# An adaptive-layernorm block on one core: GpSimd's split of hxl placed ahead of its stores, the batch loop written out, the last pair dense over all experts, the leftover tiles picked from the other pairs

## The chip, the cores and the metric

The chip is a Trainium2. The kernel runs on one of its cores, and the metric is the time of one execution on the device in microseconds; a comparison goes by the median of the runs. The core has five engines with queues of their own: TensorE (PE, whose weight loads the profile keeps apart as PEld), VectorE (DVE), ScalarE (ACT), GpSimd (POOL) and SyncE (SP), which only issues transfers. Each engine works through its own list of instructions in order; semaphores join the lists.

## The reference, cut to what matters

```python
mod = (silu(c) @ wmod).reshape(8, 6, 1, 256)      # sa, ca, ga, sb, cb, gb; |ga|, |gb| at least 0.25
h = layernorm(x) * (1 + ca) + sa                  # x: 8 batches, 2048 tokens, 256 channels
q, k, v = rotary(h @ wq.T), rotary(h @ wk.T), h @ wv.T
x = x + ga * (softmax(q @ k.T / 16) @ v) @ wo.T   # attention over 2048 keys, one head
h = layernorm(x) * (1 + cb) + sb
e = argmax(softmax(relu(h @ w1 + b1) @ w2 + b2))  # one expert of eight for each token
x = x + gb * (h @ expert_W[e] + expert_b[e])
```

## The kernel before, in words

**Pairs and stages.** The 2048 tokens of a batch are taken 256 at a time: a pair of two tiles of 128 rows, eight pairs to a batch, 64 in all. A step of the program works on four pairs at once. Stage A normalizes and modulates a pair of the next batch (pair n + 8) and projects its k, q and v; stage B attends for pair n; stage C takes pair n - 1 through the second layernorm and the router; stage D multiplies tokens by their experts. Stage A is missing in the last batch. Large products are made of values split into a high and a low part, three matmuls in place of one: ScalarE makes the high part (`pth`, `hxh`, `qh`) and VectorE or GpSimd subtracts it for the low part (`ptl`, `hxl`, `ql`).

**Attention in a step.** TensorE scores 2048 keys in four banks `S`, VectorE takes the row maximum, ScalarE writes the exponentials `prob` (line 719), TensorE transposes them into two banks `W` (line 1424, `turn_prob`), ScalarE copies a bank to `pth` (727, `prob_high`), VectorE subtracts it to get `ptl` (996), and TensorE weighs the values with both (1438, `weigh`). This happens four times for each of the two tiles. Between the first two transposes and the first `weigh` TensorE does the projections of stage A (`project_k`, `project_q`, `project_v`: 36 matmuls at line 1347, from `hxh` and `hxl`); in the last batch two blocks of scores stand there.

**Routing and experts.** Stage C ends in `route` (VectorE picks the expert of each token) and `rank` (each token gets a slot behind those of the same expert). A token's row (z, the normalized value; x, the value so far; the gate; its number in the output) is scattered by GpSimd, at line 585, to its slot in `expert_rows`, a ring in DRAM with a part for each expert. As soon as an expert has 128 rows they are a full tile: VectorE picks two tiles in each step (`pick`), SyncE loads them into `taken_rows` with the expert's bias in `y`, TensorE multiplies, VectorE adds the bias (1133), GpSimd multiplies by the gate and adds x (563 and 565, `gate_rows`) and stores the 128 rows to their places (572, `store_rows`). Experts run six pairs behind. `keep_x1` (754) is ScalarE's copy of a pair's x into `row`, from which the scatter takes it; it waits until the scatter of the pair before has landed.

**GpSimd's order.** In a step GpSimd does the rstd of stage C, the rotary additions of the next keys and queries, `ql`, the rstd of stage A, `hidl`, then the gates and stores of both expert tiles, the two scatters, and last `hxl` for the next projection (`low_a`, 530):

```python
if g.D:
    for u in range(FULL):
        gate_rows(g, u)
        store_rows(g, u)
if g.C:
    scatter(g.nC, g.bC)
if g.A:
    low_a(g.nA + 1)
```

**Loops.** All engines run the same `walk`: the steps of batch 0, a loop over batches 1 to 6, and batch 7. In each batch the first two and the last step are written out and the steps between them are an inner loop (in batch 0 the first two and the last three). So the program holds each form of a step once, and jumps back at the end of a batch (line 111) and of an inner step (106).

**The end.** After the last step the last pair goes through stage C alone: layernorm, router, `route`, `rank`, scatter. Three late tiles are picked ahead of that (`LEFT`) and sixteen behind it (`LAST`, in two rounds of eight, `pick_last`), nineteen in all, among them tiles that are not full. SyncE loads each (a load of the rows and one of the bias), TensorE transposes and multiplies it (`late_turn`, 1488; `late_expert`), VectorE does the rest (1272, 1274, 1276, the last of them adding x), and GpSimd stores it (638).

Of the kernel before, what the change touches and what calls it, by code (L numbers as in the profile page):

```python
# [22 lines left out]

# [7 lines left out]
F32R = mybir.dt.float32r  # L31
# [6 lines left out]
P = 128  # L38
# [11 lines left out]
SPARE = 3 * P  # L50
# [3 lines left out]
LEFT = 3  # L54
LAST = 16
LEVELS = (TOKENS - (BATCH * PAIRS - LAG) * FULL * P - LEFT * P) // P
KEEP = SEQ
ROW = 3 * DIM + 4
DEEP = 7
# [6 lines left out]
assert SURE * PAIR - (FULL - 1) * P > EXPERTS * (P - 1) and SURE * PAIR - (LEFT - 1) * P > EXPERTS * (P - 1)  # L66
assert LEVELS * P == (SURE + 1) * PAIR - LEFT * P and LAST >= (LEVELS * P + EXPERTS * (P - 1)) // P

# [13 lines left out]
class Stages:  # L82


    def __init__(self, b, i, b_like, i_like):
# [8 lines left out]
        self.pick = LAG - 1 <= n_like < BATCH * PAIRS  # L94
# [6 lines left out]
def walk(eng, step):  # L101
# [9 lines left out]
    with eng.Fori(1, BATCH - 1) as b:  # L111
        batch(b, 1, 2, 1)
    batch(BATCH - 1, BATCH - 1, 2, 1)
# [14 lines left out]
def adaln_block(nc, x, wq, wk, wv, wo, w1, b1, w2, b2, expert_W, expert_b, c, wmod, cos_t, sin_t, out):  # L128
    ctx = ExitStack()
    with ctx:  # L130
# [9 lines left out]
        def dram(name, shape, dt=F32):  # L140
# [18 lines left out]
        w2h, w2l = (sb(s, [P, EXPERTS], F32R) for s in ("w2h", "w2l"))  # L159
# [40 lines left out]
        slot_f, slot = sb("slot_f", [P, 2]), sb("slot", [P, 2], I32)  # L200

        taken = sb("taken", [P, LEFT, EXPERTS])
        pending = sb("pending", [P, LEFT, EXPERTS])
        top = sb("top", [P, 2, 8])
        chosen = turned_x[:, :, :, :].rearrange("p a c t -> p (a c t)")[:, 0:8 * LEVELS * EXPERTS].rearrange(
            "p (k f) -> p k f", k=8)
        marks = turned_x[:, :, :, :].rearrange("p a c t -> p (a c t)")[:, 0:LEFT * LEFT * EXPERTS].rearrange(
            "p (k f) -> p k f", k=LEFT)
# [6 lines left out]
        chosen_now = sb("chosen_now", [P, LEFT, EXPERTS])  # L215
        chosen_e = sb("chosen_e", [P, EXPERTS])
        level, pending_all = in_over(0, LEVELS, EXPERTS), in_over(72, LEVELS, EXPERTS)
        code = sb("code", [P, 2, 8])
        tile_at, tile_expert = sb("tile_at", [P, LEFT], I32), sb("tile_expert", [P, LEFT], I32)
        last_at, last_expert = (in_over(144 + 16 * k, 2, 8).bitcast(I32) for k in range(2))  # L220
        lowest, full_lap = in_over(176, 1, EXPERTS)[:, 0, :], in_over(184, 1, EXPERTS)[:, 0, :]
        begin_i = in_over(192, LEFT, EXPERTS).bitcast(I32)
# [52 lines left out]
        stored = [sem(f"stored{u}") for u in range(FULL)]  # L275
        late_in, late_bias, late_stored = ([sem(f"{name}{u}") for u in range(DEEP)]
# [17 lines left out]
        CONSTS = 10  # L294
        Q_SCALE = float(DIM) ** -0.5
        x_tok, out_tok = x.rearrange("b s d -> (b s) d"), out
        Z, X, G, ID = slice(0, DIM), slice(DIM, 2 * DIM), slice(2 * DIM, 3 * DIM), slice(3 * DIM, 3 * DIM + 1)

# [9 lines left out]
        LATE = LEFT + LAST  # L308
# [8 lines left out]
        def _(sp):  # L317
# [164 lines left out]
            sp.wait_ge(picked, BATCH * PAIRS - LAG + 1)  # L482
            for u in range(2):
                sp.wait_ge(scattered[u], 16 * (BATCH * PAIRS - 1))
            for j in range(LEFT):
                load_late(j, tile_at[0:1, j:j + 1], tile_expert[0:1, j:j + 1])
            sp.wait_ge(p_turned, 2 * KB * BATCH * PAIRS)
            for u in range(2):
                sp.wait_ge(scattered[u], 16 * BATCH * PAIRS)
            for j in range(LAST):  # L490
                sp.wait_ge(picked_last, j // 8 + 1)
                load_late(LEFT + j, last_at[0:1, j // 8, j % 8:j % 8 + 1], last_expert[0:1, j // 8, j % 8:j % 8 + 1])

            for u in range(FULL):
                sp.wait_ge(stored[u], 16 * (BATCH * PAIRS - LAG))
            for j in range(DEEP):
                sp.wait_ge(late_stored[j], 16 * len(range(j, LATE, DEEP)))

        @block.gpsimd
        def _(pool):  # L500
# [10 lines left out]
            pool.iota(begin_i[:, :, :], [[UNIT * P, LEFT], [1, EXPERTS]], base=WHOLE, channel_multiplier=0  # L511
# [94 lines left out]
            def step(g):  # L606
# [1109 lines left out]
```

## Time and profile before

| | |
|---|---|
| time, median of 3 runs | 2557.23 us (2549.68 to 2561.05) |
| profiled execution | 2558.14 us, span 2556.4 us |
| TensorE busy | 2335.6 us, 91% of the span, 16804 matmuls |
| VectorE busy | 1796.2 us, 70% |
| ScalarE busy | 1025.1 us, 40% |
| GpSimd busy | 975.8 us, 38% |
| mean granted TensorE clock | 0.969 |
| transfers | 239.28 MB, 94 GB/s over the span |

The time is what one execution took on the device. The span runs from the first instruction in the trace of the profiled execution to the last. The share of an engine is its busy time over the span, so an average over the start, the batches and the end, which have different limits. The granted clock is the share of TensorE's full clock that it was given.

### The profile page before, as it was taken

To read this page: it belongs to the slowest core of one execution; us is meant where nothing else is said; L and a number is where in the kernel's file an instruction comes from. 1 tells how busy PE (TensorE), PEld (TensorE's weight loads), DVE (VectorE), ACT (ScalarE), POOL (GpSimd) and SP (SyncE) were. 2 spreads that over 40 slices of the span, in tenths; PEclk is the share of its full clock that TensorE was granted. 3 is DMA by queue.
4 is the path that set the end of the run, shared out by engine and by line. 5 is a ranking of instruction groups with operands and counts; after the bars stand their busy time and mean duration, and the time that the engine had idled before them with its cause. 6 is when DMAs were issued, how large, how long until landed. Compare 5 with 4: busy or idle time off the path is not lost.

```text
span 2556.4 us, 56319 instructions
## 1 busy us (share of the span) xinstructions
PE 2335.6 (91%) x16804; PEld 2153.2 (84%) x16804; DVE 1796.2 (70%) x4734; ACT 1025.1 (40%) x2268; POOL 975.8 (38%) x1096
## 2 busy tenths in 40 slices
PE   7899989999999998999989998999989999998974
PEld 6799988888888888888888888888888888888864
DVE  7766777777777777677776777777776777755556
ACT  2444444343443444343443344333344343533321
POOL 4323254344444344334434334344344344422223
PEclk9999999999999999999999999999999999999986
DMA  6211232232232233233232232232232233222226
GB/s 214 65 67 60 68 114 84 83 107 95 75 112 93 78 99 100 72 107 98 76 107 88 77 104 95 79 108 90 80 105 91 75 107 97 68 81 82 78 79 184
DMA packets 139264, 239.28 MB, mean 94 GB/s; under 512 B 16225, under 2 KB 91617, under 8 KB 139089
## 3 DMA queue, kind: packets, MB, share of 16 engines
q1 hardware_dynamic: 114304, 154.13, 20.3%
q0 software_dynamic: 16720, 68.31, 6.9%
q10 hardware_dynamic: 8064, 14.68, 1.5%
q8 instruction: 88, 1.44, 0.2%
q14 instruction: 88, 0.71, 0.1%
HBM read 148.80 MB, written 88.26 MB: 93 GB/s over the span
## 4 chain that ended last, share of the span: by engine, by line
PE 60%; POOL 14%; issue 11%; DVE 7%; ACT 3%; DMA 2%; SPq 1%; POOLq 1%; ACTq 0%; DVEq 0%
PE S L1347 29%; PE O L1438 19%; PE W L1424 6%; POOL y L565 3%; POOL y L563 3%; POOL out_rows L572 3%; PE M L1347 3%; POOL expert_rows L585 3%; POOL hxl L530 2%; DVE xa L923 1%; ACT pth L727 1%; PE M L1355 1%; DMA expert_rows<-row,slot 1%; PE S L1488 1%; DVE y L1133 1%
## 5 line engine op out<-in xcount | busy, mean ns | idle before, releaser
L1438 PE MATMUL O<-vh,pth 128*128 128x256 f32 x2048 | 591.2, 289 | 23.2 <-DVE ptl L996 23.2
L1438 PE MATMUL O<-vh,ptl 128*128 128x256 f32 x2048 | 579.6, 283 | 0.0
L1438 PE MATMUL O<-vl,pth 128*128 128x256 f32 x2048 | 578.9, 283 | 0.0
L727 ACT ACTIVATE pth<-W 128x512 fp32r<-128x512 f32 x512 | 291.1, 595 | 566.9 <-PE W L1424 561.1
L996 DVE TENSOR_TENSOR ptl<-W,pth 128x512 fp32r<-128x512 f32 x512 | 337.0, 684 | 194.3 <-ACT pth L727 193.6
L985 DVE TENSOR_REDUCE bank_max<-S 128x1 f32<-128x512 f32 x512 | 342.3, 684 | 142.4 <-PE S L1347 142.3
L1347 PE MATMUL S<-kh,qh 128*128 128x512 f32 x1024 | 427.8, 418 | 7.2 <-DVE y L1133 4.1
L1438 PEld LDWEIGHTS O<-vh,pth 128*128 128x128 f32 x2048 | 391.3, 191 | 33.5 <-DVE ptl L996 27.5
L1347 PE MATMUL S<-kh,ql 128*128 128x512 f32 x1024 | 406.0, 396 | 0.0
L1347 PE MATMUL S<-kl,qh 128*128 128x512 f32 x1024 | 405.3, 396 | 0.0
L719 ACT ACTIVATE prob<-S,neg_max 128x512 f32<-128x512 f32 x512 | 344.8, 686 | 147.2 <-DVE neg_max L991 130.0
L1438 PEld LDWEIGHTS O<-vl,pth 128*128 128x128 f32 x2048 | 391.1, 191 | 6.5
L1438 PEld LDWEIGHTS O<-vh,ptl 128*128 128x128 f32 x2048 | 390.2, 191 | 0.0
L1424 PE MATMUL W<-ident,prob 128*128 128x128 f32 x2048 | 299.6, 279 | 27.5 <-ACT prob L719 13.7
L1424 PEld LDWEIGHTS W<-ident,prob 128*128 128x128 f32 x2048 | 235.5, 143 | 32.1 <-issue 29.4
L953 DVE TENSOR_TENSOR turned_x<-S,cs 128x512 f32<-128x512 f32 x240 | 154.1, 684 | 116.8 <-PE S L1347 112.7
L530 POOL TENSOR_TENSOR ql<-q_in,qh 128x512 fp32r<-128x512 f32 x65 | 87.5, 1346 | 383.1 <-ACT qh L696 380.1
L1347 PEld LDWEIGHTS S<-kh,qh 128*128 128x128 f32 x1024 | 192.9, 188 | 46.2 <-issue 7.2
L1347 PEld LDWEIGHTS S<-kh,ql 128*128 128x128 f32 x1024 | 192.5, 188 | 45.8
L1347 PEld LDWEIGHTS S<-kl,qh 128*128 128x128 f32 x1024 | 194.1, 190 | 35.0
L563 POOL TENSOR_TENSOR y<-y,taken_rows 128x256 f32<-128x256 f32 x116 | 86.0, 741 | 305.1 <-DVE y L1133 303.3
L666 ACT ACTIVATE hmod<-M,colA 128x256 f32<-128x256 f32 x122 | 62.2, 559 | 262.5 <-PE M L1355 262.5
(261 smaller groups left out, 4713.8 us busy)
## 6 DMA issues: line engine op xcount, KB each, us to landing
taken_rows<-expert_rows SPq DMA_DIRECT2D x116, 386.0 KB, 3.3
q_in<-q_rotated SPq DMA_DIRECT2D x64, 256.0 KB
x<-in_x SPq DMA_DIRECT2D x64, 256.0 KB, 2.8
xa<-in_x SPq DMA_DIRECT2D x61, 256.0 KB
y<-in_expert_b SPq DMA_DIRECT2D x116, 128.0 KB, 3.3
q_rotated<-q_rot ACTq DMA_DIRECT2D x56, 256.0 KB, 2.3
cs<-cos_table SPq DMA_DIRECT2D x61, 128.0 KB, 2.5
cs<-sin_table SPq DMA_DIRECT2D x61, 128.0 KB, 2.6
```

The source lines that it names most:

```text
L530: pool.tensor_tensor(low, whole, high.bitcast(F32), ALU.subtract).then_inc(low_sem, 1)
L563: pool.tensor_tensor(y[:, u, :], y[:, u, :], taken_rows[:, u, G], ALU.mult).then_inc(d_gated, 1)
L565: pool.tensor_tensor(y[:, u, :], y[:, u, :], taken_rows[:, u, X], ALU.add).then_inc(d_done, 1)
L572: pool.indirect_dma_start(out_tok, bass.IndirectOffsetOnAxis(ap=taken_rows[:, u, ID].bitcast(I32), axis=0), y[:, u, :], None).then_inc(sto ...
L719: act.activation(prob[:, k * BANK:(k + 1) * BANK], S[k][:, :], ACT.Exp, bias=neg_max[:, u:u + 1], accum_out=bank_sum[:, u, k:k + 1]).then_ ...
L727: act.activation(pth[:, k % 2, :], W[k % 2][:, :], ACT.Copy).then_inc(p_high, 1)
L953: last = dve.tensor_tensor(r[:, :, :], half, table, ALU.mult)
L985: dve.tensor_reduce(bank_max[:, u, k:k + 1], S[k][:, :], AX_X, ALU.max).then_inc(maxed, 1)
L996: dve.tensor_tensor(ptl[:, k % 2, :], W[k % 2][:, :], pth[:, k % 2, :].bitcast(F32), ALU.subtract).then_inc(p_low, 1)
L1347: last = pe.matmul(out_, l_, r_, start=k == 0, stop=k == n - 1)
L1424: last = pe.transpose(W[k % 2][:, j * P:(j + 1) * P], prob[:, at:at + P], ident[:, :])
L1438: last = pe.matmul(O[:, 0:DIM], l_[:, k % 2, js], r_[:, t, :], start=(k == 0 and j == 0 and l_ is pth and r_ is vh), stop=(k == KB - 1 and ...
```

## The change

In the words of the code: GpSimd multiplies both expert tiles by their gates, adds x to both, scatters, makes `hxl`, and then stores both tiles (`step` and `gate_rows`). ScalarE's `keep_x1` stands behind the first two `pth` copies of a step in place of ahead of them. The loop over batches 1 to 6 becomes one that is unrolled when the program is built; the inner loops stay. The program then lists 8490 TensorE rows where it listed 3741. The router's second product takes four matmuls of up to 16 columns in place of six of 8, and `route` has one more VectorE operation to add the two halves.

The last pair is no longer scattered. Its tokens are multiplied by all eight experts (`dense`: four rounds, two tiles, six matmuls of 512 columns each), and VectorE keeps of each product what the token's expert gives (`dense_out`, `cand` as the mask); its bias is gathered on GpSimd, and SyncE stores the pair. The leftover tiles, now 17 (`LAST`) with `LEFT` gone, come from the other 63 pairs, so that they are picked during the last step (`levels`, `candidates`, `pick_last(0)`) and behind it (`pick_last(1)`, `pick_last(2)`). A late tile may hold rows that were stored before; they are sent to spare rows (`outside`, a comparison and a predicated copy). GpSimd adds x to a late tile (`add_late`) and stores the tile before it.

```diff
@@ walk
-    with eng.Fori(1, BATCH - 1) as b:
-        batch(b, 1, 2, 1)
-    batch(BATCH - 1, BATCH - 1, 2, 1)
+    for b in range(1, BATCH):
+        batch(b, b, 2, 1)
@@ SyncE, behind the last step
-            for j in range(LEFT):
-                load_late(j, tile_at[0:1, j:j + 1], tile_expert[0:1, j:j + 1])
-            sp.wait_ge(p_turned, 2 * KB * BATCH * PAIRS)
-            for u in range(2):
-                sp.wait_ge(scattered[u], 16 * BATCH * PAIRS)
             for j in range(LAST):
                 sp.wait_ge(picked_last, j // 8 + 1)
-                load_late(LEFT + j, last_at[0:1, j // 8, j % 8:j % 8 + 1], last_expert[0:1, j // 8, j % 8:j % 8 + 1])
+                if j == 5:
+                    sp.wait_ge(p_turned, 2 * KB * BATCH * PAIRS)
+                load_late(j, last_at[0:1, j // 8, j % 8:j % 8 + 1], last_expert[0:1, j // 8, j % 8:j % 8 + 1])
+            sp.wait_ge(final_done, 1)
+            sp.dma_start(token_rows(out_tok, BATCH * PAIRS - 1), y_final[:, :, :]).then_inc(final_stored, 16)
@@ GpSimd
-            def gate_rows(g, u):
+            def gate_rows(g):
+                for u in range(FULL):
+                    pool.wait_ge(rows_in[u], 16 * (g.nD + 1))
+                    pool.wait_ge(d_y, FULL * g.nD + u + 1)
+                    pool.tensor_tensor(y[:, u, :], y[:, u, :], taken_rows[:, u, G], ALU.mult).then_inc(d_gated, 1)
+                for u in range(FULL):
+                    pool.wait_ge(d_gated, FULL * g.nD + u + 1)
+                    pool.tensor_tensor(y[:, u, :], y[:, u, :], taken_rows[:, u, X], ALU.add).then_inc(d_done, 1)
...
                 if g.D:
-                    for u in range(FULL):
-                        gate_rows(g, u)
-                        store_rows(g, u)
+                    gate_rows(g)
                 if g.C:
                     scatter(g.nC, g.bC)
                 if g.A:
                     low_a(g.nA + 1)
+                if g.D:
+                    for u in range(FULL):
+                        store_rows(g, u)
...
+            for j in range(LAST):
+                add_late(j)
+                if j > 0:
+                    store_late(j - 1)
+                if j == ROUTED:
+                    for u in range(2):
+                        pool.wait_ge(final_expert, 1)
+                        pool.indirect_dma_start(y_final[:, u, :], None, expert_b,
+                                                bass.IndirectOffsetOnAxis(ap=slot[:, u:u + 1], axis=0)
+                                                ).then_inc(final_bias, 16)
+            store_late(LAST - 1)
@@ ScalarE, step
-                if g.C:
-                    keep_x1(g.nC)
                 if g.B:
                     prob_high(g.n, 0, 0)
                     prob_high(g.n, 0, 1)
+                if g.C:
+                    keep_x1(g.nC)
@@ VectorE, route, late tiles and dense_out
+                dve.tensor_tensor(logits[:, :, :], logits[:, :, :], sums[:, :, EXPERTS:], ALU.add).then_inc(routed, 1)
...
+                chain(dve.tensor_scalar(outside[:, j % 3:j % 3 + 1], rows[:, RANKED:RANKED + 1],
+                                        first_code[:, of, at:at + 1], None, ALU.is_lt))
+                dve.copy_predicated(rows[:, ID].bitcast(I32), outside[:, j % 3:j % 3 + 1], spare_i[:, j % DEEP:j % DEEP + 1])
...
-                dve.wait_ge(d_gated, FIRST_LATE + j + 1)
-                dve.tensor_tensor(y_, y_, rows[:, X], ALU.add).then_inc(d_done, 1)
...
+                        dve.scalar_tensor_tensor(out=y_final[:, u, :], in0=dense_sum[u][:, k * DIM:(k + 1) * DIM],
+                                                 scalar=cand[:, u, e:e + 1], in1=y_final[:, u, :], op0=ALU.mult,
+                                                 op1=ALU.add).then_inc(dense_kept[u], 1)
@@ VectorE, step and behind it
+                if not g.ahead:
+                    levels()
                 if g.C:
                     rank(g.nC)
                 if g.B:
                     prob_low(g.n, 1, 3)
+                if not g.ahead:
+                    candidates()
+                    pick_last(0)
...
             moments_c(final.nC)
-            apply_c(final.nC, final.bC)
+            pick_last(1)
+            pick_last(2)
+            apply_final()
@@ TensorE, router_logits and dense
-                    last = product(M[:, u * EXPERTS:(u + 1) * EXPERTS],
-                                   [((hidh[:, us], hidl[:, us]), (w2h[:, :], w2l[:, :]))])
+                    at = 2 * EXPERTS * u
+                    pe.matmul(M[:, at:at + 2 * EXPERTS], hidh[:, us], w2hl[:, :], start=True, stop=False)
+                    last = pe.matmul(M[:, at:at + EXPERTS], hidl[:, us], w2h, start=False, stop=True)
...
+                    for k, ((l_, r_), ch) in enumerate(itertools.product(((hxh, weh), (hxh, wel), (hxl, weh)), range(CH))):
+                        last = pe.matmul(dense_sum[u][:, :], l_[:, ch, us], r_[:, 2 * r:2 * r + 2, ch, :],
+                                         start=k == 0, stop=k == 3 * CH - 1)
```

GpSimd in the last step of a batch with stage A, before: the list from `hidl` on, with both tiles of `y`.

```order
L530 TENSOR_TENSOR hidl<-hmod,hidh 128x256
L530 TENSOR_TENSOR kl<-k_stage,kh 128x2x512
L563 TENSOR_TENSOR y<-y,taken_rows 128x256
L565 TENSOR_TENSOR y<-y,taken_rows 128x256
L572 DMA out_rows<-y,taken_rows 16768x256
L563 TENSOR_TENSOR y<-y,taken_rows 128x256
L565 TENSOR_TENSOR y<-y,taken_rows 128x256
L572 DMA out_rows<-y,taken_rows 16768x256
L585 DMA expert_rows<-row,slot 16384x772 x2
L530 TENSOR_TENSOR hxl<-hmod,hxh 128x512
```

The same place now (a count at a row's end says that the row stands so many times):

```order
L532 TENSOR_TENSOR hidl<-hmod,hidh 128x256
L532 TENSOR_TENSOR kl<-k_stage,kh 128x2x512
L566 TENSOR_TENSOR y<-y,taken_rows 128x256 x2
L569 TENSOR_TENSOR y<-y,taken_rows 128x256 x2
L589 DMA expert_rows<-row,slot 16384x772 x2
L532 TENSOR_TENSOR hxl<-hmod,hxh 128x512
L576 DMA out_rows<-y,taken_rows 17280x256 x2
```

Both stores have moved from between the `y` operations to behind `hxl`; `hxl` still stands behind the two scatters. The inner steps have the same order.

ScalarE in the last step of the last batch, before: from the exponentials of the first tile to those of the second.

```order
L719 ACTIVATE prob,bank_sum<-S,neg_max 128x512 x4
L754 ACTIVATE row<-x 128x2x256
L727 ACTIVATE pth<-W 128x512 x4
L672 ACTIVATE hxh<-M 128x512
```

The same place now:

```order
L736 ACTIVATE prob,bank_sum<-S,neg_max 128x512 x4
L744 ACTIVATE pth<-W 128x512 x2
L771 ACTIVATE row<-x 128x2x256
L744 ACTIVATE pth<-W 128x512 x2
L689 ACTIVATE hxh<-M 128x512
```

The copy of `row` has moved behind two of the four `pth`; so it stands in every step.

## Rows read from the trace of the kernel before

In a list of waits a row names the engine and line that waited and what released it, then the total in us, how many times, and the longest in us. In a timeline a row has the start and the duration in us, engine, line, operation, output and inputs; brackets at its end hold the engine's idle time ahead of it and what ended that. In the windows a row has the stretch and its length in us, the busy us of TensorE, its weight loads, VectorE, ScalarE and GpSimd with their instructions, the granted clock, the share of the DMA engines and GB/s. In the chain a row has the start, the duration and the work. Times are from the start of the span.

**Rows 1.** Waits of TensorE, from 324 to 2200 us.

```profile
PE S L1347 <- POOL hxl L530: 93.5, 44, 4.1
PE W L1424 <- issue: 13.6, 6, 2.7
PE W L1424 <- ACT prob L719: 9.9, 6, 2.5
PE S L1347 <- DVE y L1133: 4.1, 7, 0.6
```

**Rows 2.** Windows: these 44 waits, a pair, batch 0, a last-batch pair.

```profile
324.73:2162.56 1837.83, 1719.14 (x12528) 1592.36 (x12528) 1325.02 (x3493) 760.15 (x1686) 743.54 (x829) 0.98 0.29 92
1093.40:1130.73 37.33, 35.26 (x261) 32.70 (x262) 26.67 (x72) 14.86 (x34) 14.53 (x17) 1.00 0.29 92
95.70:324.73 229.03, 229.03 (x1685) 211.99 (x1684) 158.49 (x414) 97.52 (x220) 67.78 (x78) 1.00 0.19 63
2380.02:2414.07 34.05, 31.98 (x222) 29.41 (x221) 20.27 (x60) 12.99 (x31) 9.68 (x11) 0.95 0.23 77
```

**Rows 3.** Timeline of GpSimd in one pair, from 1119 us.

```profile
1119.98 0.73 POOL L563 TENSOR_TENSOR y<-y,taken_rows 128x256 f32<-128x256 f32 x1 [5.51 <-DVE y L1133]
...
1122.33 1.06 POOL L572 DMA_INDIRECT out_rows<-y,taken_rows  x1 [0.81 <-POOL y L565]
...
1125.77 1.01 POOL L572 DMA_INDIRECT out_rows<-y,taken_rows  x1 [0.78 <-POOL y L565]
1127.08 0.96 POOL L585 DMA_INDIRECT expert_rows<-row,slot  x1 [0.30 <-issue]
1128.34 0.96 POOL L585 DMA_INDIRECT expert_rows<-row,slot  x1 [0.30 <-issue]
1129.33 1.27 POOL L530 TENSOR_TENSOR hxl<-hmod,hxh 128x512 fp32r<-128x512 f32 x1
```

**Rows 4.** Timeline of all engines, the same pair, 1124 to 1135 us.

```profile
1124.69 0.63 ACT L672 ACTIVATE hxh<-hmod 128x512 fp32r<-128x512 f32 x1
...
1126.19 0.18 DVE L1104 MAX8 top<-pending 128x8 f32<-128x16 f32 x1 [0.23 <-issue]
...
1127.63 1.03 PE L1424 MATMUL W<-ident,prob 128*128 128x128 f32 x8
...
1129.66 0.97 DVE L918 TENSOR_SCALAR rstdC<-mvC 128x2 f32<-128x2 f32 x1
...
1132.55 1.29 DVE L953 TENSOR_TENSOR turned_x<-S,cs 128x512 f32<-128x512 f32 x2 [1.92 <-PE S L1347]
...
1133.76 1.28 DVE L996 TENSOR_TENSOR ptl<-W,pth 128x512 fp32r<-128x512 f32 x2
```

**Rows 5.** The chain that ended last, 1110 to 1137 us.

```profile
1115.37 0.56 PE M L1347 x6
...
1130.73 4.54 PE S L1347 x36
```

**Rows 6.** Waits of TensorE, from 2200 to 2474.4 us.

```profile
PE O L1438 <- DVE ptl L996: 23.2, 10, 4.8
```

**Rows 7.** Timeline of ScalarE, one pair of the last batch.

```profile
2380.20 0.63 ACT L754 ACTIVATE row<-x 128x512 f32<-128x512 f32 x1 [2.72 <-DMA expert_rows<-row,slot]
2380.74 1.06 ACT L727 ACTIVATE pth<-W 128x512 fp32r<-128x512 f32 x2
```

**Rows 8.** Waits of TensorE, from 2474.4 us, the last attention matmul's end.

```profile
PE S L1488 <- DMA k_stage<-expert_rows: 26.8, 15, 10.6
PE M L1355 <- DVE row L1033: 9.5, 1, 9.5
```

**Rows 9.** Timeline of SyncE, first and last of 32 issues for sixteen tiles.

```profile
2508.09 0.33 SPq L471 DMA_DIRECT2D k_stage<-expert_rows  x1
...
2543.98 0.33 SPq L475 DMA_DIRECT2D v_stage<-in_expert_b  x1
```

**Rows 10.** Timeline of GpSimd, the last store.

```profile
2551.62 0.96 POOL L638 DMA_INDIRECT out_rows<-v_stage,k_stage  x1 [0.32 <-DVE v_stage L1276]
```

More of the change, by code:

```diff
@@ L496, in _ @@
             for j in range(DEEP):
[L497 removed]
+                sp.wait_ge(late_stored[j], 16 * len(range(j, LAST, DEEP)))
         @block.gpsimd
@@ L1186, in _, with levels @@
             split_v(0, 1)
+            flat = level[:, :, :].rearrange("p l e -> p (l e)")
+            shift = turned_x[:, :, :, :].rearrange("p a c t -> p (a c t)")[:, 0:LEVELS * EXPERTS].rearrange(
+                "p (l e) -> p l e", l=LEVELS)
+            def levels():
+                dve.wait_ge(k_split_g, 2 * BATCH)
+                dve.wait_ge(pick_step, PICK * (BATCH * PAIRS - LAG))
+                for k in range(LEVELS):
+                    last = dve.tensor_scalar(level[:, k, :], taken[:, 0, :], float(k * UNIT * P), None, ALU.add)
+                chain(last)
@@ L1251, in step @@
                 if g.pick:
-                    pick(g.nC, g.nP, FULL if g.ahead else LEFT, g.nA + 1 if g.A else 0)
+                    pick(g.nC, g.nP, FULL, g.nA + 1 if g.A else 0)
                 if g.B:
@@ new lines, in apply_final @@
+            def apply_final():
+                for u in range(2):
+                    dve.wait_ge(scattered[u], 16 * final.nC)
+                dve.wait_ge(c_turned, final.nC)
+                for u in range(2):
+                    last = dve.scalar_tensor_tensor(out=row[:, u, Z], in0=x1[:, u, :], scalar=mvC[:, u, 0:1],
+                                                    in1=cb_row[:, :], op0=ALU.subtract, op1=ALU.mult)
+                last.then_inc(c_scaled, 1)
+                dve.wait_ge(c_rstd, final.nC + 1)
+                dve.wait_ge(c_scaled, final.nC + 1)
+                for u in range(2):
+                    last = dve.scalar_tensor_tensor(out=row[:, u, Z], in0=row[:, u, Z], scalar=rstdC[:, u:u + 1],
+                                                    in1=sb_row[:, :], op0=ALU.mult, op1=ALU.add)
+                last.then_inc(c_z, 1)
@@ L1311, in _ @@
+            pick_last(2)
+            apply_final()
+            late_low(0)
             low_c(final.nC)
-            late(range(LEFT))
-            route(final.nC)
-            dve.wait_ge(pick_step, PICK * (BATCH * PAIRS - LAG + 1))
-            for k in range(LEVELS):
-                last = dve.tensor_scalar(level[:, k, :], taken[:, 0, :], float(k * UNIT * P), None, ALU.add)
-            chain(last)
-            rank(final.nC)
-            sizes = M[:, 2 * EXPERTS:3 * EXPERTS]
-            dve.tensor_tensor(lowest, sizes, below[:, :], ALU.add)
```

258 lines of the change are left out of this document (147 added, 111 removed).

## The prediction

> **What bounds the kernel now.** I read the waits of TensorE first, over the stretch in which it projects the next batch while it attends in this one. It waits in four places there and no others [rows 1]: 93.5 us in 44 waits for `hxl` of GpSimd, 13.6 and 9.9 us at the start of a batch, and 4.1 us for VectorE's `y`. The windows say the rest: from the first to the last of these 44 waits TensorE is busy 1719.1 of 1837.8 us [rows 2], 12528 matmuls, which is 48 pairs of 261. So TensorE is the bound, and what a pair costs is its matmuls plus one hole. An undisturbed pair takes 37.33 us with 35.26 busy at a granted clock of 1.00 [rows 2]; 48 of them would be busy 1692.5, so another 26.7 us of the 1719.1 is work at the lower of the two clock levels (0.98 granted on average, 1.2 instead of 2.4 GHz for a while); it falls after some of the holes.
>
> Then I read what fills the hole. In one pair's timeline GpSimd does four `y` operations of 0.73 to 0.75 us, two stores of `out_rows`, two scatters of `expert_rows`, and only then `hxl`, which ends at 1130.60 [rows 3]. TensorE's transposes end at 1128.66 and ScalarE's `hxh`, from which `hxl` is made, at 1125.32 [rows 4]; the projections start at 1130.73 [rows 5]. The hole of 2.07 us is GpSimd's order and nothing else.
>
> In the last batch the place is another one: 23.2 us in ten waits for `ptl` [rows 6]. There ScalarE waits 2.72 us for the scatter's landing to copy `row`, and makes `pth` behind that copy [rows 7]; `ptl` is made from `pth`. A pair takes 34.05 us there, 31.98 busy at 0.95 of the clock [rows 2].
>
> Behind the last pair TensorE is mostly waiting: 9.5 us for VectorE's `row`, 26.8 us for late tiles' rows [rows 8]; SyncE issues the second sixteen tiles' loads from 2508.09 to 2544.3 [rows 9], and the last store starts at 2551.62 [rows 10].
>
> **The change, part by part.**
>
> `hxl` ahead of the stores. Both stores leave `hxl`'s way (1.06 and 1.01 us and the idle 0.81 and 0.78 ahead of them, less one such idle time that now stands ahead of the scatters) [rows 3]. From the first `y` at 1119.98: four `y` operations to 1123.1, 0.8 idle, two scatters with 0.3 between them to 1126.1, `hxl` to 1127.4. That is 1.3 us before TensorE asks (1128.66), and `hxh` is there by 1125.32. So all 93.5 us go. What becomes late instead are the stores: they end near 1130.5 instead of 1126.8. Behind them on GpSimd stands `rstdC`, which has the time (VectorE hands it over at 1130.63 now); on SyncE the next pair's row loads wait for the stores' landing, with the load of `x1` behind them, both needed more than 10 us later. These I cost at nothing; uncovered, a late load would cost its lateness once a pair.
>
> VectorE may take some of it back. TensorE needs the first `ptl` when the projections end; now that is 1135.27 (1130.73 and 4.54 us of matmuls [rows 5]) and `ptl`, two in 1.28 from 1133.76, is ready at 1134.40, 0.87 early. With the hole gone, `turned_x` could start at 1128.66 + 1.82 = 1130.48 and VectorE must be free by then. Its last operation ahead of that, `rstdC`, took 0.97 from 1129.66 and ended just behind `hxl` [rows 3, 4]; an operation as small, `top`, takes 0.18. So the margin is 0.6 + 0.87 = 1.5 us a pair. Against it stands what GpSimd's moved work holds VectorE up: at least nothing, at most `hxl` (1.27) and both stores (2.07), a wait of 0 to 1.84 us in 43 pairs, 0 to 79 us. The nearest row, `rstdC`, was held 0.8, which fits into the margin; I take 0.2 a pair, 8.6 us, for this and for `y`, on which TensorE waits already at batch starts.
>
> The Trainium skill ("SBUF — State Buffer", Who interferes with whom) says that a VectorE instruction with two SBUF inputs and a GpSimd instruction that reads SBUF exclude each other for their whole length. The held `rstdC` fits that kind of rule. By it the moved `hxl` would stop the choosing operations that start at 1126.19 for up to 1.27 us; that alone would leave the sum as it is, and with the stores it gives the first rival below.
>
> The batch loop written out. The 13.6 + 9.9 = 23.5 us at batch starts [rows 1] lie at the jump back of the outer loop; the inner loop's jumps leave no such wait. Without the jump they go. What stays at a batch start is the split of the next keys on VectorE and GpSimd: 0.7 us at each of seven, 4.9 back (bounds 0 and the 4.7 us a start that it costs now).
>
> `pth` ahead of the copy of `row`. In the last batch the exponentials end at 2377.5 (the 2.72 idle begins there [rows 7]) and the first two `pth` can follow at once, 3.2 us sooner than 2380.74, for a hole of 2.07. Eight of the ten waits, 22.2 us, go. Bounds: 0 to 23.2. In the other batches the projections hid this copy; its own wait is then hidden behind `pth`.
>
> The clock. No hole, no lower clock: the 26.7 us, and 1.7 us a pair in the last batch (0.05 of 34.05), 13.6 for eight. Between 95.70 and 324.73 TensorE was busy without a hole and the clock was 1.00 throughout [rows 2]; bounds 0 to 40.3, taken whole.
>
> Two router matmuls fewer in each pair: the six take 0.56 us [rows 5], so 0.19 a pair, 12 us if it all counted. But `route` has one operation more on VectorE (0.2), and the pairs with experts then wait for `y`. I take the 12 pairs without experts or without projections, 2.5 us.
>
> The last pair and the late tiles. VectorE gets ten small operations ahead of `rank` in the last pair (0.8 us on the path) and some sixteen behind it. `row`'s wait of 9.5 us loses the scatter's landing and gains two more rounds of choosing, about 1.2 us each: even. The saving is that rows are loaded from the end of the attention on and the second route (to 2508) is off the path. What then sets the pace is GpSimd: a late tile now costs an add (0.73), an idle time (0.8) and a store (1.06), 2.6 us, and seventeen of them 44.4, with two gathers of 1.26 (a scatter's 0.96 and 0.3). From a first add near 2492 this ends at 2539; the last store adds 1.8, and from its end to the span's end it is 3.8 as now (2552.58 to 2556.4): 2545. TensorE gets 48 matmuls of 512 columns, 0.25 us each by the 36 of half that width in 4.54 [rows 5], 12 us, or 24 at the lower clock level, and with its seventeen tiles comes to about the same. Stalls between the engines bring me to 2547, a gain of 9; bounds +25 (SyncE's 2.24 us a tile alone) and -15.
>
> **Sum**, against the profiled execution's 2558.1 (span 2556.4 and 1.7 around it, 0.9 above the median): 93.5 + 23.5 + 22.2 + 26.7 + 13.6 = 179.5 off; 8.6 + 4.9 + 0.8 = 14.3 back; 2.5 and 9 off. 176.7 in all: 2381 us. The 0.9 is far below the spread of the three runs shown, so 2381 stands for the median too.
>
> **Rivals.**
> (1) VectorE becomes late: `hxl` and one store both hold it, 2.3 us against the margin of 1.5, so 0.8 a pair on `ptl`. For it: the held `rstdC`, VectorE busy 26.7 of 37.3 us with the order fixed. Against: it idles 1.92 us ahead of `turned_x` now [rows 4]. 43 x 0.8 = 34 instead of 8.6: 2406.
> (2) The clock keeps falling, since short holes stay (0.6 us for `y` at batch starts, the route's 0.2): the 40 us stay. Against: even a hole of 2.07 us leaves the clock at 1.00 in most pairs [rows 2]. 2421.
> (3) The tail grows: dense products, GpSimd's adds and VectorE's two operations more per tile hinder each other, and TensorE stays at the lower clock, where the dense products take 24 us instead of 12. Then 2547 becomes 2567: 2401.
> (4) Slower than before: written out, the code holds 8490 TensorE rows instead of 3741, and a stall like the one at the jump back, 4.7 us, comes with new code. It decides when 40 of the 56 pairs of the later batches have one (189 / 4.7): 2570 and more. Against: the pairs outside the inner loop show no wait of the kind except at the jump [rows 1].
> (5) The order does nothing, because `hxl` waits for something else that ends as late: 93.5 and most of the 26.7 stay, 2381 + 85 + 25 = 2491. Against: [rows 3, 4] leave nothing else.
>
> **How the numbers follow.** Forecast 0.74, rivals in order 0.12, 0.05, 0.05, 0.02, 0.02. The forecast's own spread is the bounds of the tail and of the 0.2 a pair: 2350 to 2405. With rivals 1 to 3 the range that holds 8 in 10 is 2345 to 2420. A measurement of this kernel tells about 0.5% from no change; all but rival 4 are faster by more: faster 0.97, same 0.01, slower 0.02.
>
> **What would show it.** Right: no wait of TensorE on `hxl`; pairs 35.3 us apart with a clock of 1.00; no wait at batch starts above 1 us; the last batch's pairs near 30.3; `hxl` a microsecond before the transposes end; the end 70 to 75 us behind the last attention matmul. Wrong: waits of TensorE for `ptl` or `y` in each pair (rival 1), clock below 1.00 inside batches (2), more than 85 us behind the last attention matmul (3), idle times for which nothing is named, in pairs outside the inner loop (4).

## The result and the profile after

The changed kernel takes 2364.78 us (median of 4 runs, 2364.49 to 2366.72) against 2558.35 of the kernel before: a ratio of 0.925 with a 95% interval of 0.9228 to 0.9273. That is 193.6 us off where the forecast had 176.7 off, 16 us below the forecast's 2381 and inside its range.

The waits of TensorE from 324 us to the end of the last attention matmul (us in total, times, longest), where before there were [rows 1] and [rows 6]:

```profile
PE S L1434 <- DVE y L1151: 12.9, 49, 0.5
PE O L1525 <- DVE ptl L1011: 9.5, 9, 2.6
PE M L1558 <- DVE hot L1084: 3.3, 7, 0.5
```

The wait for `hxl` is gone, and so are both waits for ScalarE at batch starts. What is left is short, but for one wait of 2.6 us in the last step. The windows, with the columns of [rows 2]: from the last pair of batch 0 to the end of batch 6, one pair, batch 0, one pair of the last batch.

```profile
316.50:2057.00 1740.50, 1718.81 (x12757) 1597.88 (x12757) 1337.23 (x3645) 783.82 (x1742) 767.23 (x856) 1.00 0.31 100
1136.64:1171.59 34.95, 34.72 (x263) 32.38 (x260) 25.98 (x74) 14.92 (x35) 14.42 (x18) 1.00 0.30 97
97.50:316.46 218.96, 218.96 (x1618) 202.96 (x1616) 153.01 (x396) 92.80 (x210) 61.66 (x70) 1.00 0.18 62
2177.60:2207.50 29.90, 29.90 (x221) 27.68 (x220) 20.58 (x62) 12.89 (x31) 9.53 (x11) 1.00 0.32 98
```

A pair takes 34.95 us where it took 37.33 [rows 2], 2.38 less, though the hole read in the trace was only 2.07. The granted clock is 1.00 in all four stretches. GpSimd in the same pair, beside [rows 3]:

```profile
1163.17 1.42 POOL L566 TENSOR_TENSOR y<-y,taken_rows 128x256 f32<-128x256 f32 x2 [5.48 <-DVE y L1151]
1164.55 1.44 POOL L569 TENSOR_TENSOR y<-y,taken_rows 128x256 f32<-128x256 f32 x2
1166.16 1.06 POOL L589 DMA_INDIRECT expert_rows<-row,slot  x1 [0.17 <-issue]
1167.53 0.96 POOL L589 DMA_INDIRECT expert_rows<-row,slot  x1 [0.30 <-issue]
1168.58 1.29 POOL L532 TENSOR_TENSOR hxl<-hmod,hxh 128x512 fp32r<-128x512 f32 x1
1170.03 0.98 POOL L576 DMA_INDIRECT out_rows<-y,taken_rows  x1 [0.15 <-issue]
```

`hxl` ends 6.7 us behind the first `y` in place of 10.6, at 1169.87; the projections start at 1171.59, so it is 1.7 us early. Behind the last attention matmul (72.6 us in place of 82.0) the window and TensorE's longest waits, beside [rows 8]:

```profile
2292.40:2365.00 72.60, 40.11 (x199) 32.99 (x198) 41.79 (x144) 7.81 (x20) 35.41 (x41) 0.74 0.58 173
```

```profile
PE O L1755 <- DVE xa L1384: 8.9, 3, 6.3
PE M L1442 <- DVE row L1361: 6.7, 1, 6.7
PE S L1576 <- DMA k_stage<-expert_rows: 2.0, 2, 1.3
```

The wait for late rows, 26.8 us before, is down to 2.0; GpSimd is busy for less than half of this stretch.

### The profile page after: what moved, and what is told of

It is laid out like the page before. It is cut to its first block, busy times and chain, and to the rows that moved or that the text cites. A ratio compares the mean times of both kernels' runs of the same rounds, so it can differ in the third digit from the quotient of the medians.

```text
span 2365.0 us, 54471 instructions
## 1 busy us (share of the span) xinstructions
PE 2277.8 (96%) x16695; PEld 2108.0 (89%) x16695; DVE 1769.9 (75%) x4824; ACT 1018.7 (43%) x2265; POOL 977.9 (41%) x1112
## 4 chain that ended last, share of the span: by engine, by line
PE 80%; DVE 12%; issue 3%; ACT 3%; DMA 1%; POOL 0%; DVEq 0%; POOLq 0%; ACTq 0%; SPq 0%
PE S L1434 38%; PE O L1525 26%; PE W L1511 8%; PE M L1442 2%; PE M L1434 2%; ACT pth L744 1%; DVE ptl L1011 1%; PE S L1576 1%; DVE xa L938 1%; DVE kl L989 1%; DVE bank_max L1000 1%; DVE y L1151 1%; DVE turned_x L968 1%; PE M L1549 1%; PE S L1595 1%
## 5 line engine op out<-in xcount | busy, mean ns | idle before, releaser
L1525 PEld LDWEIGHTS O<-vh,ptl 128*128 128x128 f32 x2048 | 385.4, 188 | 0.0
L1511 PE MATMUL W<-ident,prob 128*128 128x128 f32 x2048 | 290.2, 274 | 3.1 <-ACT prob L736 3.1
```

The lines of the kernel that those rows point to most:

```text
L1511: last = pe.transpose(W[k % 2][:, j * P:(j + 1) * P], prob[:, at:at + P], ident[:, :])
L1525: last = pe.matmul(O[:, 0:DIM], l_[:, k % 2, js], r_[:, t, :], start=(k == 0 and j == 0 and l_ is pth and r_ is vh), stop=(k == KB - 1 and ...
```

## The experiments

The first four add parts of the change to the kernel before, the next four take parts out of the changed kernel or move them, three try the end and a wait that is left, and the last is a version of its own. Times are medians, each ratio against the kernel before on the same chip with its 95% interval.

| run | us | ratio |
|---|---|---|
| before + GpSimd's order | 2403.5 | 0.9386 (0.9358 to 0.9414) |
| before + loop written out | 2549.3 | 0.9960 (0.9947 to 0.9973) |
| before + row's copy later | 2523.9 | 0.9864 (0.9835 to 0.9892) |
| before + all three | 2370.1 | 0.9262 (0.9235 to 0.9288) |
| changed, hxl behind one store | 2393.8 | 0.9364 (0.9338 to 0.9390) |
| changed, hxl behind both stores | 2414.1 | 0.9445 (0.9419 to 0.9471) |
| changed, loop as a loop | 2387.9 | 0.9339 (0.9313 to 0.9366) |
| changed, row's copy as before | 2364.6 | 0.9248 (0.9222 to 0.9275) |
| changed, GpSimd's late add twice | 2370.4 | 0.9264 (0.9229 to 0.9299) |
| changed, dense rounds later | 2359.6 | 0.9227 (0.9192 to 0.9263) |
| changed, first y ahead of xa | 2349.0 | 0.9179 (0.9144 to 0.9214) |
| version with four edits | 2342.1 | 0.9168 (0.9155 to 0.9181) |

**GpSimd's order alone.**

```diff
-                    for u in range(FULL):
-                        gate_rows(g, u)
-                        store_rows(g, u)
+                    gate_rows(g)
...
                     low_a(g.nA + 1)
+                if g.D:
+                    for u in range(FULL):
+                        store_rows(g, u)
```

> The kernel before with GpSimd's new order alone (gates, x added, scatters, hxl, then the two stores); loops, row's copy, router and end are as before. Theory (GpSimd's order makes the hole ahead of the projections): no wait of TensorE for hxl is left, a pair takes 35.0 to 35.3 us in place of 37.33, and the lower clock is gone but behind the jumps back and in the last batch; 44 holes of 2.1 to 2.35 us and 13.6 us of the clock, so 2435 to 2452 us. Rival (VectorE becomes late, 0.8 us a pair on ptl): 2470 to 2480 with waits for ptl in each pair. Rival (the order does nothing): 2550 to 2560 with the wait for hxl still there.

It took 2403.5, 154.0 us off and 32 better than the theory's best. The waits of TensorE in it, to the end of the attention:

```profile
PE W L1427 <- ACT prob L722: 18.1, 8, 3.5
PE W L1427 <- issue: 6.3, 5, 2.0
PE S L1350 <- DVE y L1136: 4.1, 7, 0.6
PE O L1441 <- DVE ptl L999: 3.1, 4, 1.2
```

The two waits at batch starts stay, as expected. But `ptl`, 23.2 us before [rows 6], is down to 3.1, and that was to be the copy's doing. ScalarE's waits in the last batch tell why: before, the copy waited for the scatter's landing eight times,

```profile
ACT row L754 <- DMA expert_rows<-row,slot: 27.6, 8, 5.5
```

and in this run the only wait of the copy in that stretch is for VectorE:

```profile
ACT row L757 <- DVE x L1012: 1.4, 1, 1.4
```

With the stores behind them the scatters are issued sooner and land in time. An ordinary pair of this run (TensorE's work is as before; the trace before lacks the records of a few of its matmuls, so [rows 2] counts 261):

```profile
1043.07:1078.07 35.00, 35.00 (x265) 32.66 (x262) 25.90 (x73) 14.87 (x35) 14.41 (x18) 1.00 0.31 98
```

That is 2.33 us less than 37.33 [rows 2], for a hole of 2.07. The 48 pairs from the first of the 44 holes to the last take 1725.2 us in place of 1837.8 [rows 2], 112.6 less, of which 44 times 2.33 are 102.5. From the last projections to the end of the attention it is 273.3 in place of 309.8 us, 36.5 less; the copy alone gives 33.6 (below). The two stretches make 149 of the 154.4 us by which the profiled span is shorter.

**The batch loop written out, alone.**

```diff
-    with eng.Fori(1, BATCH - 1) as b:
-        batch(b, 1, 2, 1)
-    batch(BATCH - 1, BATCH - 1, 2, 1)
+    for b in range(1, BATCH):
+        batch(b, b, 2, 1)
```

> The kernel before with the batch loop written out and nothing else changed. Theory (ScalarE's jump back of the outer loop makes the two waits at the next batch start): the waits for prob and those with no releaser at batch starts go, 23.5 us, with the lower clock behind them, about 17 us, less up to 5 us for the next keys' split: 2517 to 2535 us, with the 44 waits for hxl unchanged. Rival (new code stalls as the jump did, wherever it is met for the first time): 2555 us or more, with idle times for which nothing is named in written-out pairs.

It took 2549.3: 8 us off, a miss by 14 us or more, though both waits for ScalarE are gone. The wait for `hxl`, up to 2200 us:

```profile
PE S L1346 <- POOL hxl L529: 115.7, 49, 4.7
```

It was 93.5 us in 44 waits [rows 1] and is now 115.7 in 49. At a batch start the jump had stood side by side with the late `hxl` and covered it; without the jump the same time shows as five more waits for `hxl`.

**The copy of row behind the first two pth, alone.**

```diff
-                if g.C:
-                    keep_x1(g.nC)
                 if g.B:
                     prob_high(g.n, 0, 0)
                     prob_high(g.n, 0, 1)
+                if g.C:
+                    keep_x1(g.nC)
```

> The kernel before with ScalarE's copy of row placed behind the first two pth and nothing else changed. Theory (in the last batch pth waits behind a copy that waits for the scatter): eight waits for ptl of the last batch go, 20 to 22 us, and the lower clock behind them, up to 13.6: 2520 to 2537 us; the other batches stay at 37.33 us a pair. Rival (the copy's wait only moves on to the next pth): 2550 to 2558, with the wait at the second weighing.

2523.9, 33.6 us off, as the theory has it. In the last batch TensorE waits 2.0 us for `ptl` in place of 23.2.

**The three together.** The three diffs above in one kernel.

> The kernel before with these three edits together; router, last pair and late tiles as before. Theory (the three account for all but the end, and the changed kernel's end is 9 us shorter): 2370 to 2380 us, granted clock 1.00 from the first projections to the last attention matmul, the end 80 to 83 us behind that. Rival (the end, or the router's two matmuls fewer, gave more than 9 us): above 2385.

2370.1, as expected, 5.3 above the changed kernel. The end behind the attention is 76.8 us, not 80 to 83:

```profile
2291.30:2368.10 76.80, 34.44 (x182) 28.52 (x181) 44.27 (x133) 9.45 (x23) 24.84 (x27) 0.71 0.59 187
```

TensorE waits 5.7 us there for `row` where it waited 9.5. So the old end gained 5.2 us from the earlier edits, and the new end and the router's matmuls together give 5.3 more. The old router is still in this run, and TensorE waits for `y` at seven batch starts only, not in each pair as in the changed kernel:

```profile
PE S L1349 <- DVE y L1135: 3.5, 7, 0.5
```

A pair takes 35.0 us with either router. This run is 33.4 us below the one with GpSimd's order alone.

**hxl behind one store, and behind both.** In `step` of the changed kernel, with `store_rows(g, 1)` left behind `low_a`; in the second run both stores stand ahead of it:

```diff
+                if g.D:
+                    store_rows(g, 0)
                 if g.A:
                     low_a(g.nA + 1)
```

> The changed kernel with hxl behind one of its two stores. Theory (only the time at which hxl is done counts): in the changed kernel hxl ends 1.7 us ahead of the projections, and a store with its idle time takes 1.3, so nothing is lost: 2364 to 2370 us, no wait for hxl. Rival (a store ahead of hxl costs its whole length): 49 times 1.3, 2425 to 2430.

> The changed kernel with hxl behind both of its stores, the y operations still grouped ahead of the scatters. Theory: hxl ends 0.85 us behind the projections' time, with TensorE's drained pipeline a hole of 0.9 to 1.15 us in some 49 pairs, too short for the clock to fall: 2408 to 2422 us with a wait for hxl in each pair. Rival (the lower clock comes with any hole): 2430 to 2450. Rival (the grouping of the y operations is what helped, not the stores): 2364 to 2370.

Both stores ahead: 2414.1, as the theory has it, with 0.78 us of wait in each of 49 pairs on average (38.0 in all). In the first window below the granted clock is 1.00 over all these holes; the second shows one of the two places in it where it fell to 0.50, for 3.4 us each (the other is at 1524 us):

```profile
PE S L1434 <- POOL hxl L532: 38.0, 49, 1.9
```

```profile
324.00:2300.00 1976.00, 1921.76 (x14150) 1777.53 (x14149) 1522.64 (x4019) 870.12 (x1942) 814.62 (x918) 1.00 0.30 97
944.00:947.40 3.40, 3.40 (x19) 3.40 (x18) 1.17 (x3) 1.69 (x2) 0.72 (x1) 0.50 0.68 155
```

One store ahead: 2393.8, where 2364 to 2370 was expected. `hxl` is hardly waited for, but `ptl` is, in nearly every pair:

```profile
PE O L1526 <- DVE ptl L1012: 22.3, 46, 2.6
...
PE S L1435 <- POOL hxl L532: 2.1, 6, 0.4
```

VectorE in that pair, and then GpSimd, show what is late:

```profile
1181.27 0.18 DVE L1123 MAX8 top<-pending 128x8 f32<-128x16 f32 x1 [0.23 <-issue]
1181.48 1.54 DVE L1125 TENSOR_TENSOR turned_x<-pending,top 128x32 f32<-128x32 f32 x1
```

```profile
1181.66 1.30 POOL L532 TENSOR_TENSOR hxl<-hmod,hxh 128x512 fp32r<-128x512 f32 x1
```

An operation on 32 elements a partition takes 1.54 us: it ends at 1183.02, as `hxl` does at 1182.96. In the changed kernel `hxl` comes sooner, from 1168.58 to 1169.87, and the same operation loses little:

```profile
1169.36 0.18 DVE L1122 MAX8 top<-pending 128x8 f32<-128x16 f32 x1 [0.23 <-issue]
1169.57 0.35 DVE L1124 TENSOR_TENSOR turned_x<-pending,top 128x32 f32<-128x32 f32 x1
```

All that VectorE does between there and `ptl` comes 1.2 us later in this run. So 1.2 us more on VectorE cost 0.59 us a pair (29.0 us over 49 pairs): this is the first rival's outcome, VectorE late on `ptl`, made by `hxl` alone, and the changed kernel escapes it by where `hxl` falls.

**The loop as a loop again, in the changed kernel.** The loop's diff above, turned round.

> The changed kernel with the loop over batches 1 to 6 as a loop again. Theory (with hxl early, nothing covers ScalarE's jump back any more): 5 batch starts lose 6 to 8 us each with the clock behind them, 2394 to 2402 us; the waits are those for prob and those with no releaser. Rival (writing it out is worth the 8 us that it gave alone): 2370 to 2376.

2387.9: 23.2 us more, 4.6 for each of five jumps, below the expected 29 to 37 but far above the 8 of the loop alone. The waits are the ones expected:

```profile
PE W L1512 <- ACT prob L737: 14.6, 7, 3.6
...
PE W L1512 <- issue: 3.2, 1, 3.2
```

They make 17.8 of the 23.2 us. In the kernel before with GpSimd's order the same edit, together with the copy's, gave 33.4 (2403.5 to 2370.1); why a jump costs more there no run shows.

**The copy as before, in the changed kernel.** The copy's diff turned round.

> The changed kernel with ScalarE's copy of row ahead of the first two pth, as before. Theory (with the scatters ahead of the stores they land in time, and the copy has nothing to wait for): 2364 to 2368 us, pairs of the last batch 29.9 to 30.1. Rival (the two edits give their gains apart): 2395 to 2400, with waits for ptl in the last batch.

2364.6: it is worth nothing here.

**One more addition on GpSimd for each late tile.** It computes what nothing reads.

```diff
+                pool.tensor_tensor(q_rot[:, j % 2, :], y_, late_rows[j % DEEP][:, X], ALU.add)
                 pool.tensor_tensor(y_, y_, late_rows[j % DEEP][:, X], ALU.add).then_inc(d_done, 1)
```

> The changed kernel with one more addition of 128x256 on GpSimd for each of the seventeen late tiles, into a buffer that nothing reads. Theory of the prediction (GpSimd's add, idle time and store set the pace of the late tiles): 17 times 0.73 and the idle time with it, 12 to 14 us more, 2377 to 2379 us. Rival (the path goes from TensorE to ScalarE, VectorE and back tile by tile, and in the end through the ring of seven buffers; GpSimd is busy 35.4 of the end's 72.6 us): 2365 to 2370 us, as only a few adds lie on that path.

2370.4: 5.6 us more where GpSimd's pace asks for 12 to 14, and just above the rival's range. GpSimd's busy time behind the attention rose from 35.41 to 48.27 us, 12.9 more:

```profile
2289.64:2367.43 77.79, 39.61 (x199) 32.10 (x198) 44.57 (x148) 7.79 (x20) 48.27 (x58) 0.76 0.56 165
```

By 0.76 us for one (12.9 by seventeen) that is as much as some seven of the seventeen additions, an estimate. So GpSimd does not set the pace of the late tiles, nor is it quite beside the path.

**The dense rounds three late tiles later.**

```diff
-        ROUTED, DENSE, DENSES = 3, 5, EXPERTS // 2
+        ROUTED, DENSE, DENSES = 3, 8, EXPERTS // 2
```

> The changed kernel with the four dense rounds three late tiles later (from the ninth tile on in place of the sixth). Theory (the last loads wait for the store of the tile seven before them, and dense rounds delay those stores): the stores of tiles 7 to 9 come 3 to 6 us sooner, the end 2 to 5 us shorter: 2360 to 2363 us. Rival (GpSimd's pace, or TensorE's work as such, sets the end): 2364 to 2366. Rival (the dense rounds then end last, with gate, add and the pair's store behind them): 2367 to 2372.

2359.6, 5.2 off, the way the theory has it and 0.4 below its range. In the chain that ended last of the changed kernel (start, us, what) a dense round, a late tile's store and the next load into the same buffer follow one another:

```profile
2338.32 1.67 PE O L1755 x6
2339.99 1.40 PE M L1755 x6
...
2344.74 4.98 DMA out_rows<-v_stage,k_stage
...
2349.88 3.56 DMA k_stage<-expert_rows
```

With the rounds later this pair of transfers stands ahead of them, and the dense work covers more of what follows:

```profile
2317.86 3.32 DMA out_rows<-v_stage,k_stage
2321.33 4.90 DMA k_stage<-expert_rows
```

The theory left out what holds the rounds up in the changed kernel. VectorE cannot take over the first round before the last pair's biases have landed, TensorE waits 6.3 us for that ahead of the second round, and this round then runs at a granted clock of 0.50 and takes 5.49 us where the third and fourth take 3.07 (VectorE's row, the second round in the chain, its window):

```profile
2321.28 0.48 DVE L1384 SCALAR_TENSOR_TENSOR xa<-O,cand,xa 128x256 f32<-128x256 f32 x1 [4.95 <-DMA xa<-in_expert_b,slot]
```

```profile
2322.60 2.93 PE O L1755 x6
2325.53 2.56 PE M L1755 x6
```

```profile
2322.60:2328.09 5.49, 5.49 (x13) 4.27 (x14) 1.75 (x6) 0.00 (x0) 1.72 (x2) 0.50 0.50 158
```

With the rounds later nothing waits for the biases, and TensorE's wait for `xa` is 1.9 us in place of 8.9. The edit moves the rounds off the biases and off the ring of buffers at once, so how much of the 5.2 us belongs to which is not shown.

**The first y ahead of xa, on VectorE.**

```diff
+                if g.D:
+                    expert_out(g, 0)
                 if g.A:
                     apply_a(g.nA + 1)
                 if g.D:
-                    expert_out(g, 0)
                     expert_out(g, 1)
```

> The changed kernel with VectorE's first y (the bias added to the first expert tile) ahead of the normalizing of xa in place of behind it. Theory (the 0.23 us for which TensorE waits for y in each pair with experts is VectorE's order): that wait goes in 43 pairs, and at batch starts about 0.3 us of 0.5; pairs 34.75 us, 2352 to 2357 us. Rival (TensorE then waits for the next thing, xa's transposes): 2362 to 2366 with a wait for xa in each pair.

2349.0, 15.8 off, more than the theory's 8 to 13. No wait for `y` is left, and in a pair TensorE is busy all through:

```profile
PE O L1526 <- DVE ptl L1011: 9.3, 9, 2.6
PE S L1435 <- DVE kl L989: 4.2, 7, 0.6
```

```profile
1268.32:1302.90 34.58, 34.58 (x263) 32.32 (x260) 26.57 (x74) 14.67 (x35) 14.55 (x17) 1.00 0.30 99
```

A wait of 0.23 us was worth 0.37 a pair (34.95 less 34.58). A pair with the old router takes 35.0 without this wait, so it is only with `y` first that the router's fewer matmuls shorten a pair with experts.

**A version with four edits.** The last two, and on VectorE:

```diff
+                if not g.ahead:
+                    levels()
                 if g.B:
                     prob_low(g.n, 1, 2)
...
-            pick_last(1)
-            pick_last(2)
             apply_final()
+            pick_last(1)
+            pick_last(2)
```

> The changed kernel with four edits: VectorE's first y ahead of xa, the dense rounds three late tiles later, the ten operations of the levels ahead of the last step's third ptl (VectorE idle there 1.6 us, GpSimd without y operations) in place of behind y, and the second and third choice of late tiles behind the last normalizing in place of ahead of it. Theory (the terms stand in different places and add up): 15.8 and 5.2 us as each gave alone, about 2 of the 2.6 us for which the last attention's ptl is late, 1 to 1.8 us of the 6.7 for which TensorE waits for row: 2338 to 2343 us. Rival (the stretches behind the attention hide one another, so that only y and the dense rounds count): 2343 to 2346.

2342.1 (2341.76 to 2344.66, 5 runs), in the theory's range, though 0.9 us from the rival's, and 22.7 below the changed kernel; the two ratios' intervals do not meet. Of the two new edits the levels' shows: from the last projections to the end of the attention it takes 271.7 us where the run with `y` first takes 274.0. The later choice of late tiles does not: the end is 68.5 us, and 67.3 with the dense rounds later alone. The ten operations of the levels in the changed kernel, and then in this one:

```profile
2285.95 2.63 DVE L1216 TENSOR_SCALAR k_stage<-taken 128x8 f32<-128x8 f32 x10
```

```profile
2263.63 0.82 DVE L1216 TENSOR_SCALAR k_stage<-taken 128x8 f32<-128x8 f32 x10
```

In the first GpSimd works on `y` at the same time, and a `weigh` of the last step waits the 2.6 us seen above; here GpSimd is idle, and the longest wait for `ptl` is 1.1:

```profile
PE O L1526 <- DVE ptl L1011: 7.0, 9, 1.1
```

## Why the prediction was right, and where it was not

**hxl ahead of the stores: the mechanism right, the size too small.** For the 48 pairs of [rows 2] the forecast's terms make 1707.6 us (1837.8 less 93.5, 23.5 and 26.7, with 8.6 and 4.9 back); they took 1692.8, so 14.8 of the 16 us by which the forecast was high lie there. The forecast named a pair of 35.3 us; its own terms make 35.46 (37.33 less 2.07, with 0.2 back), and it is 34.95. Against that a batch start costs more than was set down: two pairs there take 36.0 and 36.2 us, 2.2 over two ordinary ones, where the forecast had 0.7. The step took the 93.5 us of idle rows [rows 1] for the cost of the holes. Measured, a hole of 2.07 costs 2.33 (GpSimd's order alone), a wait of 0.23 costs 0.37, and one of 0.78 costs 1.0 (49.3 us over 49 pairs, with both stores ahead). The Trainium skill ("TensorE: Matmul & The Clock Gate", Step-by-step: what each phase is for) says that a matmul's drain is hidden only by the matmul behind it. The rows agree in the direction: a hole lays the drain bare and they count it as busy, since TensorE is busy 35.26 us in a pair with the hole [rows 2] and 35.00 in one without, with the same matmuls.

**0.2 us a pair back on VectorE: near in size, by another cause.** The wait for `y` is 0.23 a pair, 12.9 us in all where 8.6 was set down. But the 0.2 was set down for VectorE held up by GpSimd's moved work, and for the `y` of the batch starts. The first costs nothing in the changed kernel: its waits for `ptl` are nine, where a late VectorE would give one in each pair. The wait for `y` came with the router. With the old one TensorE waits for `y` only at seven batch starts, and with the new one TensorE comes earlier and `route` ends one operation later, as the prediction says in its part on the router. That VectorE has `xa` ahead of `y` is the other condition, since exchanging them removes the wait.

**The margin of VectorE: wrong.** The prediction gave 1.5 us and said that stopping the choosing operations for up to 1.27 would leave the sum as it is. With one store ahead one of them is stopped for 1.2 us longer than in the changed kernel, and it costs 0.59 a pair. So the margin left is nearer 0.6, and the first rival, given 0.12, was close by: only the place at which `hxl` now falls keeps it away.

**The batch loop: right in the sum, wrong by itself.** 23.5 us were set down for the jump. Undone in the changed kernel it is 23.2, clock included; alone it is 8, since the late `hxl` stood behind the jump. The prediction did not see that the two terms lean on one another.

**pth ahead of the copy: the wait named rightly, the cure not needed.** Alone it gives 33.6 of the forecast 22.2 + 13.6. In the change it gives nothing, as GpSimd's order already lands the scatter in time. The prediction traced the 2.72 us of idle time to the scatter's landing [rows 7] but did not ask what issuing the scatters sooner does to it. The sum did not suffer, because the term is counted once.

**The clock: right.** 40.3 us were set down whole; the clock is 1.00 in the windows of the attention. The second rival falls there, and the run that has both stores ahead says more: behind 49 holes of 0.78 us the clock fell twice.

**The router's matmuls: as small as forecast.** The changed kernel is 5.3 us below the three edits, and in the profiled executions the end alone gives 4.2 (76.8 to 72.6); the attention ends 1.1 us later (2292.40 against 2291.30). A pair of batch 0, which has no experts yet, takes 32.80 us in place of 33.02, but a pair with experts 34.95 in place of 35.0: there the wait for `y` takes the gain back, as forecast.

**The end: the right number by a wrong step.** Forecast were 9 us off, and it is 9.4. But the step said that GpSimd's 2.6 us a tile sets the pace, and the doubled addition cost 5.6 us where that asks for 12 to 14. In the chain stand in its place: tile by tile from TensorE to ScalarE, VectorE and back with the dense rounds between; the landing of the last pair's biases, for which TensorE waits 6.3 us; and at last a store and a load through one of seven buffers. The prediction counted the two gathers of these biases as 1.26 us of GpSimd each and left out that VectorE, and TensorE behind it, wait for their landing. More than half of the gain came from elsewhere: 5.2 of the 9.4 us with the first three edits. The ten operations of the levels, 0.8 us in the prediction, took 2.6.

**Rivals 3 to 5.** Rival 3 falls with the end's 72.6 us, where it had more than 85, though one dense round of four did run at the lower clock (0.50). Written-out code showed no stall: all of the attention is without a wait that has no releaser. Rival 5 is refuted by the order alone, 154 us.

## What to carry to other kernels

Put what the bound engine waits for ahead of work that nobody awaits, but look at every other landing that the new order moves: here it also removed a wait on another engine, for which a second edit had been made. Terms read from one trace add up only if their waits do not stand side by side; the loop was worth 8 us alone and 23 in the changed kernel, where `hxl` is early. A short wait of a busy TensorE is worth more than its idle row, so the last 0.2 us in a step that runs 43 times is worth an exchange of two instructions.

## What the runs showed of the hardware

**VectorE held by GpSimd, also with one input.** `rstdC`, an addition of a constant on 2 elements a partition, in batches 1 to 6 (count, busy us, mean ns of one), before and after:

```profile
L918 DVE TENSOR_SCALAR rstdC<-mvC 128x2 f32<-128x2 f32 x48 | 44.6, 929 | 1.6
```

```profile
L933 DVE TENSOR_SCALAR rstdC<-mvC 128x2 f32<-128x2 f32 x50 | 8.5, 169 | 1.7
```

Before, `hxl` on GpSimd overlapped it in 45 of the 50 pairs that the trace shows from 290 to 2170 us, as in [rows 3, 4], and both ended within 0.1 us of one another; in the five others it took 0.17 us. Now it meets nothing. The levels show the same, 2.63 us beside GpSimd's `y` and 0.82 without, while a `MAX8` that starts within `hxl` keeps its 0.18. The Trainium skill ("SBUF — State Buffer", Who interferes with whom) says that VectorE shares a port pair with GpSimd which one of them holds for a whole instruction, and that both a `tensor_tensor` with two SBUF inputs and a `tensor_scalar` in a two-port mode want it. The 1.54 us of `turned_x`, with two inputs, and the rows of `rstdC` agree. `rstdC` has one input, so the rule for two, under which the prediction set it, is not the one that bears on it; in which mode it ran no trace shows.

**What a jump costs.** Five jumps back of a batch's length cost 23.2 us in the changed kernel, 4.6 each, and no wait of TensorE lies at the inner loops' jumps. The Trainium skill ("Runtime: NRT & Kernel Launch", Instruction fetch mechanics) says that a taken branch to code outside the fetched window stops until it is fetched, and that code in sequence streams. The runs fit, but none measured the fetch itself.
